# A GRU inside a fused kernel: eight steps share the rows of a PSUM tile, and the reset gate's input term is summed on TensorE

## The edit

Eight steps now form a round. In the banks of r and z a quadrant's 32 rows hold the 8 steps x 4 states of a round. At the start of a round one selection by 32 columns of the identity writes the input's parts of all eight steps into the bank, for z and, new, for r; the steps of the round then accumulate onto it. For that the stationary operand of the r and z matmuls is 32 columns wide instead of 4: the state's own four, placed where the step's rows are, and zeros from the widened `hid` buffer elsewhere. The selection is done once in 8 steps instead of once in each. VectorE's add of `gi_r` is gone: ScalarE's sigmoid reads the step's four columns of the transposed bank. The input projection of r is laid out like that of z, with its bias added by a matmul, and ScalarE copies both at steps 27 and 28 of a chunk; 12 instead of 10 matmuls make it. The update scan reads the step's part of `upd_mul`. The hn matmuls are as before.

```diff
...
+HID = 3 * HB
+ROUND = QF // B
+ROUNDS = STEPS // ROUND
...
-        r_bias = sb("r_bias", [P, HALVES])
+        r_bias = sb("r_bias", [P, HALVES, P])
...
-        hid = [sb(f"hid{i}", [P, 3 * HB + 2]) for i in range(2)]
+        hid = [sb(f"hid{i}", [P, (2 * ROUND - 1) * HID + 2]) for i in range(2)]
         turned_r = sb("turned_r", [P, BLOCK])
-        r_arg = sb("r_arg", [P, HALVES, B])
         z_rows = sb("z_rows", [P, BLOCK])
         cand_mul = sb("cand_mul", [P, 3 * HB])
         cand_in = sb("cand_in", [P, (STEPS - 1) * 3 * HB + 3 * BLOCK])
         cand_out = sb("cand_out", [P, 3 * HB])
         upd_mul = sb("upd_mul", [P, 3 * BLOCK])
-        gi_z = sb("gi_z", [P, D])
-        gi_r = sb("gi_r", [P, HALVES, STEPS, B])
+        gi_rz = sb("gi_rz", [P, 2 * D])
...
+        def gate_round(ps, quad):
+            return ps[QF * quad:QF * quad + QF, 0:BLOCK].rearrange("p (c f) -> p c f", c=HALVES)
...
-            return slot(hid[i % 2][:, 2:2 + 3 * HB], 3, which)
+            return slot(hid_part(i, 2), 3, which)
+
+        def hid_part(i, first):
+
+            at = (ROUND - 1) * HID + first
+            return hid[i % 2][:, at:at + 3 * HB]
+
+        def hid_in_round(i, k):
+
+            first = ROUND - 1 - i % ROUND
+            columns = hid[i % 2][:, HID * first + 2:HID * (first + ROUND) + 2]
+            return columns.rearrange("p (m c n) -> p c n m", c=HALVES, n=3)[:, k, 0, :]
...
+        def of_step(turned, i):
+
+            at = B * (i % ROUND)
+            return turned[:, :, at:at + B]
...
+        GI_COPY_AT = (27, 28)
...
-            def copy_gi_z(q):
-
-                act.wait_ge(gi_summed, q + 1)
-                if runs_after(q, 1):
-                    act.wait_ge(gi_used, q)
-                nc.scalar.activation(gi_z[:, :], ps_gi[:, 0:D], ACT.Copy).then_inc(gi_z_ready, 1)
-
-            def place_gi_r(q):
-
-                for half in range(HALVES):
-                    nc.scalar.activation(
-                        gi_r[:, half, :, :],
-                        ps_gi[:, D + half * P:D + (half + 1) * P].rearrange("p (s b) -> p s b", b=B),
-                        ACT.Identity, bias=r_bias[:, half:half + 1]).then_inc(gi_r_ready, 1)
+            def copy_gi(q, gate):
+
+                if gate == 0:
+                    act.wait_ge(gi_summed, q + 1)
+                    if runs_after(q, 1):
+                        act.wait_ge(gi_used, q)
+                nc.scalar.activation(gi_rz[:, D * gate:D * (gate + 1)], ps_gi[:, D * gate:D * (gate + 1)],
+                                     ACT.Copy).then_inc(gi_ready, 1)
...
-                act.wait_ge(r_arg_ready, n + 1)
-                nc.scalar.activation(slot(cand_mul[:, :], 3, 2), r_arg[:, :, :], ACT.Sigmoid).then_inc(cand_parts, 1)
+                act.wait_ge(r_turned, n + 1)
+                nc.scalar.activation(slot(cand_mul[:, :], 3, 2), of_step(halves_of(turned_r[:, :]), s), ACT.Sigmoid)\
+                  .then_inc(cand_parts, 1)
...
-                        if s == STEPS - 2:
-                            copy_gi_z(c + 1)
+                        if s in GI_COPY_AT:
+                            copy_gi(c + 1, GI_COPY_AT.index(s))
                         if s == STEPS - 1:
-                            place_gi_r(c + 1)
                             place_in(c + 1)
...
-            nc.vector.memset(slot(upd_mul[:, 0:3 * HB], 3, 1), -1.0).then_inc(masks_ready, 1)
+            nc.vector.memset(turned_slot(upd_mul[:, :], 3, 1), -1.0).then_inc(masks_ready, 1)
...
             def turn_rh(c, n, s):
                 dve.wait_ge(r_summed, n + 1)
                 nc.vector.transpose(turned_r[:, :], ps_r[:, 0:BLOCK]).then_inc(r_turned, 1)
-                dve.wait_ge(r_turned, n + 1)
-                if s == 0:
-                    dve.wait_ge(gi_r_ready, HALVES * (c + 1))
-                nc.vector.tensor_tensor(r_arg[:, :, :], halves_of(turned_r[:, :])[:, :, 0:B], gi_r[:, :, s, :],
-                                        ALU.add)\
-                  .then_inc(r_arg_ready, 1)
...
-                nc.vector.tensor_tensor_scan(hid[(s + 1) % 2][:, 0:3 * HB], upd_mul[:, 0:3 * HB],
-                                             hid[s % 2][:, 2:2 + 3 * HB], 0.0, ALU.mult, ALU.add).then_inc(h_ready, 1)
+                at = 3 * HB * (s % ROUND)
+                nc.vector.tensor_tensor_scan(hid_part(s + 1, 0), upd_mul[:, at:at + 3 * HB], hid_part(s, 2), 0.0,
+                                             ALU.mult, ALU.add).then_inc(h_ready, 1)
...
-            def input_z(q, s):
-
-                n = STEPS * q + s
-                if s == 0:
-                    pe.wait_ge(gi_z_ready, q + 1)
-
+            def input_r(q, rnd):
+
+                if rnd == 0:
+                    pe.wait_ge(gi_ready, GI_COPIES * (q + 1))
+                input_round(q, rnd, 0, ps_r, r_turned)
+
+            def input_z(q, rnd):
+
+                last = input_round(q, rnd, 1, ps_z, z_rows_ready)
+                if rnd == ROUNDS - 1:
+                    last.then_inc(gi_used, 1)
+
+            def input_round(q, rnd, gate, ps, emptied):
+
+                n = STEPS * q + ROUND * rnd
                 if runs_after(n, 1):
-                    pe.wait_ge(z_rows_ready, n)
+                    pe.wait_ge(emptied, n)
                 for quad in range(QUADS):
-                    last = nc.tensor.matmul(gate_out(ps_z, quad), ident[:, B * s:B * s + B],
-                                            gate_cols(gi_z, None, 0, quad), start=True, stop=False,
+                    last = nc.tensor.matmul(gate_round(ps, quad), ident[:, QF * rnd:QF * (rnd + 1)],
+                                            gate_cols(gi_rz, None, gate, quad), start=True, stop=False,
                                             skip_group_check=True)
-                if s == STEPS - 1:
-                    last.then_inc(gi_used, 1)
+                return last
 
             def gru_step(c, s):
                 n = STEPS * c + s
@@ -677,36 +697,38 @@
                 for ps, gate, summed in ((ps_r, 0, r_summed), (ps_hn, 2, hn_summed), (ps_z, 1, z_summed)):
                     for k in range(HALVES):
                         for quad in range(QUADS):
-                            last = nc.tensor.matmul(gate_out(ps, quad), hid_cols(s, k), gate_cols(w_hh, k, gate, quad),
-                                                    start=(gate != 1 and k == 0), stop=(k == HALVES - 1),
-                                                    skip_group_check=True)
+                            if gate == 2:
+                                last = nc.tensor.matmul(gate_out(ps, quad), hid_cols(s, k),
+                                                        gate_cols(w_hh, k, gate, quad), start=(k == 0),
+                                                        stop=(k == HALVES - 1), skip_group_check=True)
+                            else:
+                                last = nc.tensor.matmul(gate_round(ps, quad), hid_in_round(s, k),
+                                                        gate_cols(w_hh, k, gate, quad), start=False, stop=True,
+                                                        skip_group_check=True)
                     last.then_inc(summed, 1)
...
+                if k < 0 and col < HALVES:
+                    last = nc.tensor.matmul(ps_gi[:, P * col:P * (col + 1)], r_bias[:, col, :], ident[:, :],
+                                            start=(col == 0), stop=False, skip_group_check=True)
+                elif k < 0:
+                    last = nc.tensor.matmul(ps_gi[:, P * col:P * (col + 1)], ones[0:1, 0, :],
+                                            z_bias[0:1, P * col - D:P * (col + 1) - D], start=False, stop=False,
...
+            RZ_AT = (1, 2, 4, 5, 7, 11, 13, 14, 16, 17, 23, 25)
...
+                    rnd, left = divmod(s + 1, ROUND)
+                    after = (c, rnd) if rnd < ROUNDS else (c + 1, 0)
+                    next_round = gru and left == 0 and after[0] < CHUNKS
                     if gru:
                         gru_step(c, s)
+                    if next_round:
+                        input_r(*after)
...
-                    if gru and s < STEPS - 1:
-                        input_z(c, s + 1)
-                    elif pre:
-                        input_z(c + 1, 0)
+                    if next_round:
+                        input_z(*after)
...
```

More of the change, by code:

```diff
@@ L147, in build @@
         r_turned = sem("r_turned")
-        r_arg_ready = sem("r_arg_ready")
         z_rows_ready = sem("z_rows_ready")
@@ L157, in build @@
         gi_summed = sem("gi_summed")
-        gi_z_ready = sem("gi_z_ready")
-        gi_r_ready = sem("gi_r_ready")
+        gi_ready = sem("gi_ready")
         in_summed = sem("in_summed")
@@ L194, in build @@
         CLEARS, BIASES, POOL_CONSTS = 8, 2 + HALVES, 5
+        GI_COPIES = 2
         CONV_OPS = HALVES * TAPS
@@ L373, in _ @@
             nc.scalar.activation(table_warm[:, :], b_in[:, 0:1], ACT.Sigmoid)
-            copy_gi_z(0)
```

(38 more changed lines are left out.)

## The program it belongs to

```python
def cell(h, x):
    gi = x @ W_ih + b_ih
    gh = h @ W_hh + b_hh
    i_r, i_z, i_n = jnp.split(gi, 3, axis=-1)
    h_r, h_z, h_n = jnp.split(gh, 3, axis=-1)
    r = jax.nn.sigmoid(i_r + h_r)
    z = jax.nn.sigmoid(i_z + h_z)
    n = jnp.tanh(i_n + r * h_n)
    h_new = (1.0 - z) * n + z * h
    return (h_new, h_new)
...
x = x + _L0_ffn_ref(_L0_cond_ref(cond_2048, x, ...), ...)
x = x + _L1_ffn_ref(_L1_cond_ref(x, cond_2048[:, None, :], L1_cond_b), ...)
```

## Baseline

| | |
|---|---|
| time, median of 3 runs | 546.05 us (545.81 to 546.63) |
| the profiled execution: time, span | 543.57 us, 541.8 us |
| PE (TensorE matmul) busy | 500.4 us (92%), 15458 instructions |
| PEld (weight load) busy | 360.1 us (66%) |
| DVE (VectorE) busy | 398.4 us (74%), 1951 instructions |
| ACT (ScalarE) busy | 194.6 us (36%) |
| POOL (GpSimd) busy | 100.2 us (18%) |
| granted TensorE clock | full in all slices |
| chain that ended last | DVE 38%, PE 36%, ACT 17%, issue 8% |

### Its profile

How to read it: one execution, slowest core, us unless ns; L and a number is a source line. 1 busy time by engine, 2 the same in 40 slices (tenths; PEclk the granted TensorE clock), 3 DMA queues, 4 the chain that set the end, 5 groups by cost and what they waited for, 6 DMA issues and landing times.

```text
span 541.8 us, 35103 instructions
## 1 busy us (share of the span) xinstructions
PE 500.4 (92%) x15458; PEld 360.1 (66%) x15458; DVE 398.4 (74%) x1951; ACT 194.6 (36%) x994; POOL 100.2 (18%) x521
## 2 busy tenths in 40 slices
PE   8899899998999989999999989999899999999897
PEld 6555566666667667766677666766677666776576
DVE  2566667676888778777788778787787777787775
ACT  3222243333433333333433334343433334333331
POOL 1111111111111122111121112211121112211100
PEclk9999999999999999999999999999999999999999
DMA  6600000000000000000000000000000000000000
GB/s 187 237 4 4 4 23 5 4 4 14 15 4 5 14 24 4 4 4 13 25 4 5 5 22 15 4 4 15 23 5 4 5 13 15 4 4 5 22 4 19
DMA packets 6250, 10.79 MB, mean 20 GB/s; under 512 B 1105, under 2 KB 5457, under 8 KB 5842
## 3 DMA queue, kind: packets, MB, share of 16 engines
q1 hardware_dynamic: 6098, 8.55, 4.8%
HBM read 7.50 MB, written 1.05 MB: 16 GB/s over the span
## 4 chain that ended last, share of the span: by engine, by line
DVE 38%; PE 36%; ACT 17%; issue 8%; POOL 0%; POOLq 0%; DVEq 0%
PE ps_r L680 15%; DVE turned_r L471 9%; ACT hid L386 8%; ACT cand_mul L381 8%; DVE cand_out L488 8%; DVE r_arg L475 7%; DVE hid L503 6%; PE ps_gu L754 5%; DVE hidden L531 4%; DVE act_gate L520 4%; PE ps_z L666 2%; PE ps_z L680 2%; PE ps_hn L680 2%; PE ps_gu L828 2%; PE ps_gi L703 1%
## 5 line engine op out<-in xcount | busy, mean ns | idle before, releaser
L381 ACT ACTIVATE cand_mul<-r_arg 128x8 f32<-128x8 f32 x256 | 55.6, 217 | 266.9 <-DVE r_arg L475 266.3
L680 PE MATMUL ps_r<-w_hh,hid 128*4 128x64 f32 x4096 | 105.1, 220 | 34.9 <-DVE hid L503 23.3
L342 POOL TENSOR_TENSOR hist<-hid,ones 128x8 f32<-128x8 f32 x256 | 53.3, 208 | 412.9 <-DVE hid L503 412.9
L471 DVE STREAM_TRANSPOSE turned_r<-ps_r 128x64 f32<-128x64 f32 x256 | 63.4, 248 | 75.7 <-PE ps_r L680 73.7
L680 PEld LDWEIGHTS ps_r<-w_hh,hid 128*4 128x4 f32 x4096 | 57.8, 88 | 80.5 <-DVE hid L503 77.9
L680 PE MATMUL ps_hn<-w_hh,hid 128*4 128x64 f32 x4096 | 104.1, 219 | 0.0
L680 PE MATMUL ps_z<-w_hh,hid 128*4 128x64 f32 x4096 | 104.0, 219 | 0.0
L666 PE MATMUL ps_z<-gi_z,ident 128*4 128x64 f32 x2048 | 75.6, 219 | 0.1
L479 DVE STREAM_TRANSPOSE cand_in<-ps_hn 128x64 f32<-128x64 f32 x256 | 74.5, 291 | 0.0
L386 ACT ACTIVATE hid<-cand_out 128x8 f32<-128x8 f32 x256 | 55.7, 218 | 43.9 <-DVE cand_out L488 43.9
L503 DVE TENSOR_TENSOR_SCAN hid<-upd_mul,hid 128x24 f32<-128x24 f32 x256 | 53.2, 208 | 24.7 <-ACT hid L386 0.7
(11 more groups left out here) (111 smaller groups left out, 481.3 us busy)
## 6 DMA issues: line engine op xcount, KB each, us to landing
gate_up<-in_gu SPq DMA_DIRECT2D x1, 2048.0 KB, 8.6
x_pre<-in_x_c SPq DMA_DIRECT2D x8, 128.0 KB, 2.1
down<-in_dn SPq DMA_DIRECT2D x1, 1024.0 KB, 9.5
x_res<-in_x_c SPq DMA_DIRECT2D x8, 128.0 KB, 3.0
out_c<-out_sb SPq DMA_DIRECT2D x8, 128.0 KB, 1.7
w_hh<-in_w_hh SPq DMA_DIRECT2D x1, 768.0 KB, 6.5
w_ih<-in_w_ih SPq DMA_DIRECT2D x1, 512.0 KB, 4.1
w_ih<-in_w_ih SPq DMA_DIRECT2D x1, 256.0 KB, 4.1
```

The costliest lines, as they stand in the source:

```text
L381: nc.scalar.activation(slot(cand_mul[:, :], 3, 2), r_arg[:, :, :], ACT.Sigmoid).then_inc(cand_parts, 1)
L471: nc.vector.transpose(turned_r[:, :], ps_r[:, 0:BLOCK]).then_inc(r_turned, 1)
L680: last = nc.tensor.matmul(gate_out(ps, quad), hid_cols(s, k), gate_cols(w_hh, k, gate, quad), start=(gate != 1 and k == 0), stop=(k == HAL ...
```

## Measured

The kernel now needs 4.1% less time.

The kernel after takes 522.91 us (median, 521.93 to 524.15) against 545.93 us before: a ratio of 0.9585, 95% interval 0.957 to 0.960, or 23 us less. The forecast was 498 us.

A forecast was written before the change was run, and what follows sets the result against it. The recurrence chain of 256 steps was taken to set the end, TensorE's 92% being overlap and filler. 256 x (0.19 - 0.01) = 46 us, with the copies 48: about 498 us, 8 times in 10 between 489 and 526.

The forecast's parts named there:

- The add's removal: On each step's recurrence chain: sigmoid and candidate scan start earlier without VectorE's add; gain 0.14 to 0.20 us, taken as 0.19.
- its bounds of 0.14 to 0.20 us: Per-step gain from removing the add, depending on whether the transpose of hn overlaps the first transpose or follows it.
- The wider load: First weight load of each step: 32 columns instead of 4 add about 12 ns, interpolated from 88 and 140 ns.
- That the load is charged once per step: r matmuls: the four quadrants were estimated to load side by side, so about 12 ns counts once per step.
- The rival of the forecast: Quadrant loads served one after another, 16 x 12 ns: r 0.19 us later, end near 552 us; slower given 0.07.
- The selections as slack: On TensorE: the selections saved lie in its slack, so they were given no gain in the sum.
- The path of z as having room: z's sigmoid and transpose, beside the scan and tanh, have room and move up with them; no cost charged.
- The copies moved from the end of a chunk: ScalarE's copies moved away from the chunk's end: perhaps 2 us gained in all.

## Looking back

### Why the prediction was wrong

**The outcome and its cause.** Forecast were 498 us and a gain of 48 us; measured were 522.9 us and 23 us. The time lies inside the stated range of 489 to 526 us, but 25 us of the gain are missing. The direction was right: VectorE's add lay on the chain of every step, and with the add alone left out of the kernel before, it took 506.1 us instead of 545.2 us. What failed above all is the size of one term: the price of the 32-column weight load with which each step's first matmul starts. It was put at 0.01 us a step and measured 0.06 us. With r's recurrent matmuls alone made 4 columns wide again, the new kernel fell from 522.9 to 507.2 us, so the 32 columns cost about 16 us in 256 steps, some 11 of them because the columns lie 24 bytes apart (523.7 against 512.4 us with columns side by side).

**The add's removal: 0.19 us a step forecast, 0.175 us measured.** From the transpose of r to the candidate scan it was 0.731 us before and is 0.556 us now. The sigmoid moved up by 0.20 us, but the other input of the scan, the transpose of hn, is now the last to end: in one step of the trace at 281.38 us against the sigmoid's 281.36 us. The chain of waits of the kernel after names it in place of the sigmoid:

```profile
284.64 0.25 DVE turned_r L488
284.89 0.28 DVE cand_in L490
285.18 0.02 issue
285.20 0.22 DVE cand_out L499
```

The forecast had this limit in its bounds of 0.14 to 0.20 us and took a value 0.015 us too high: 4 us.

**The wider load: 0.01 us forecast, 0.06 us measured.** This is the step that failed. From the first load of r to the transpose of r it was 0.482 us on average and is 0.545 us now. The forecast interpolated between a 4-column load of 88 ns and a 128-column load of 140 ns. Two things were wrong with that.

- The 140 ns belong to the loads of the transposes alone; the other 128-column loads, with 288 of the down projection among them, took about 190 ns. From 87 to 190 ns the same interpolation gives 103 x 28/124 = 23 ns, an estimate. With 32 columns side by side the load took 109 ns, 22 ns more than the 87 ns of the 4 columns of `hid`. The Trainium skill, page "TensorE: Matmul & The Clock Gate", section "LDWEIGHTS (loading the stationary operand)", puts a load at columns/1.2 ns, whatever the number of rows; by that 28 more columns are an estimate of 23 ns, and the runs agree with this difference. They do not agree with the time of a whole load: 32 columns would be 27 ns by that formula, and the trace shows 109 ns.
- The columns do not lie side by side. `hid` interleaves state, candidate and a copy for the scan, for two halves, so the columns of one load are 24 bytes apart. At that spacing the load took 144 ns. With 32 columns read from a buffer of zeros instead of from the state, the kernel took 523.7 us at 24 bytes and 512.4 us at 4 bytes. So of the 57 ns over 87 ns, about 35 ns are the spacing and 22 ns the number of columns. The Trainium skill, page "Advanced Engine Details and Errata", section "SBUF Cachelines", says that accesses which each fall on another 16-byte line pay a penalty; at 24 bytes every column does, and the runs agree in direction: 109 against 144 ns.

The difference between the forecast 0.01 and the measured 0.063 us, times 256, is 13 us, about half of what was missing. For the spacing the load alone is shown as the cause, since the matmuls of those two kernels are otherwise the same. The kernels with 4 columns also write 4 instead of 32 rows with each matmul, so for the other 6 us (from 512.4 to 506.8 us, with both r and z narrow) load and matmul were not told apart.

**That the load is charged once per step: right.** The four quadrants' loads overlap with one another and with running matmuls. The first load of hn starts 0.23 us after the first load of r, against 0.17 us before: 16 wide loads stand ahead of it, and the delay of 0.06 us is that of one. The rival of the forecast, loads served one after another with an end near 552 us, needed a delay of all 16, 16 x 12 ns = 0.19 us for r by the forecast's price and 16 x 57 ns = 0.9 us by the measured one; neither was seen. With z's matmuls alone made narrow the kernel took 521.2 us, about 2 us less.

**The selections as slack: some 6 us lost instead of nothing.** Selecting once in 8 steps instead of in each was taken as neither a gain nor a loss. But two selections, r's and z's, are now queued in the last step of a round, and TensorE runs through to the next step. In the trace the new state then waits for TensorE: from the candidate scan to the next step's first load it was 0.755 us on average before and is 0.778 us now, and 0.023 x 256 = 6 us. Of this some 4 us lie in the last steps of the rounds, the longest of which took about 2.04 us against the usual 1.86 us. This is read from the trace; no run moved the selections. Nor is TensorE's slack the same once the add is gone: with the add left out of the kernel before, which selects in every step, TensorE was busy for 97% of the span, and 74% of the chain lay on it. That kernel took 506.1 us, and the new one with r's and z's matmuls 4 columns wide 506.8 us, so the rounds neither gained nor cost much against selecting in each step.

**The path of z as having room: it has none left.** Its transpose ended 0.064 us before the tanh in the median step before, and 0.002 us before it after; both must be done for the update scan. This has cost nothing that can be measured yet: from the candidate scan to the update scan it is 0.494 us in the median step, where it was 0.492 us.

**The copies moved from the end of a chunk: forecast 2 us gained, none seen.** From update scan to update scan the step over a chunk's end took 1.99 us on average before, hardly above the usual 1.97 us, so there was almost nothing to win; after it takes 1.93 us against 1.86 us.

**The first steps, in no term of the forecast.** The first eight steps took 18.3 us instead of 16.9 us in the profiled executions. TensorE ran no matmul for 1.9 us there (0.9 us before), and then the granted clock was half of the full one for 3.4 us, which it was not before. This is some 2 us in that execution.

The sum by measured terms, for all 256 steps: 256 x (0.175 - 0.063 - 0.023) = 23 us, the measured change of the medians. The missing 25 us are 13 for the load, 4 for the add, 6 for TensorE's late start and 2 for the copies.

### What to carry to other kernels

When a change widens a stationary operand, price the load that waits for the newest data, not the loads in the queue behind it: nearly all that was paid here, about 0.06 us in every step, was paid for the former. Read that price from a load of the same column spacing, and take the common group of a shape, not its cheapest. And look at what becomes last once a serial operation is removed: here the transpose of hn was the last to end by 0.02 us, and in the kernel without the add and without rounds TensorE itself became the longest part of the chain.

A layout of `hid` with each state's columns side by side would take most of the load's price back, by the run with adjacent columns up to 11 us; that layout itself, with the scan writing to it, was not tried.

### What the runs showed of the hardware

Mean time of one float32 weight load of 128 rows, over the whole span (the granted clock was full in all but a few us):

| columns, spacing | ns |
|---|---|
| 4, 4 bytes | 84 |
| 4, 24 bytes | 87 to 89 |
| 32, 4 bytes | 108 to 111 |
| 32, 24 bytes | 143 to 145 |
| 128, 4 bytes | mostly 188 to 200, up to 209 (140 in transposes) |

Unexpected was that 32 spaced columns take longer than the 128 adjacent ones of a transpose. Only two spacings were measured, so these runs do not tell at which spacing the price begins.
